# A new issue schedule for the selective-scan stage of a Mamba block, with its decay-share products moved behind the state transposes

## The chip, the cores and the metric

One core of a Trainium2 chip runs the whole kernel. The metric is device time in microseconds (us). The engines are TensorE (PE, matmuls and transposes), VectorE (DVE, elementwise work and the scan), ScalarE (ACT, activations and copies), GpSimd (POOL, elementwise work) and SyncE (SP, which issues the transfers). Each runs its own instructions in order, and they meet through semaphores.

## The reference

The kernel computes one adaLN block on x of shape (2, 4096, 256), in float32. A conditioning row gives six modulation vectors. Then:

```
h = layernorm(x) * (1 + ca) + sa
yf, yb = sigmoid(mamba(h)), sigmoid(mamba(h reversed in time))
x = x + ga * (layernorm(0.5 * (yf + yb)) + h)
x = x + gb * ffn(layernorm(x) * (1 + cb) + sb)

mamba: xi, z = split(h @ in_proj.T)              # 256 -> 2 x 512
       xi = silu(causal conv of 4 taps over time(xi) + b)
       dt, B, C = split(xi @ x_proj.T)           # 64, 16, 16
       dt = softplus(dt @ dt_w.T + dt_b)
       h_t = exp(dt * A) * h_{t-1} + dt * xi * B_t  # 16 states for each of 512 channels
       y = (sum over states of h_t * C_t + xi * D) * silu(z)
       return y @ out_proj.T                     # 512 -> 256
```

The ffn is a gated pair 256 -> 1024, two layers 1024 -> 1024 with gelu, and 1024 -> 256.

## The kernel before, in words

There are two stages. `mamba` runs both scans (first the backward pass, then the forward pass), and `ffn` (line 1481 on) joins the two results and runs the feed-forward layers. The change is in `mamba` alone.

**Chunks and units.** Time is cut into chunks of 512 steps. A pass has 16 chunks (8 for each of two batch rows, which alternate), and `NALL` is 32. Channels lie on the 128 partitions, four blocks of 128. One chunk is `NU` = 32 units: unit k is one of 16 states for two of the four channel blocks, units 0 to 15 for the first two blocks and 16 to 31 for the others. Each engine has a function `body(ch)` which walks k from 0 to 31. I call the work that an engine issues for one k its slot k, and the two halves of a slot g = 2k and 2k + 1. Every number in the schedule tables is such a g.

**The life of a unit.** ScalarE makes its decays exp(dt A) (`decay`, line 1126, one for each g, into one of three PSUM banks `DA`, which it may refill only when the scan three steps back is over). GpSimd makes dt·xi·B into a ring of four (`weigh_b`, 1283). VectorE scans (1400, two scans for a unit). ScalarE keeps the last state (`keep_state`, 1077). The state is then multiplied by C in slot k + 4: on GpSimd for the 12 units in `P_UNITS` (`weigh_c`, 1294), on VectorE for the other 20 (1408). VectorE takes C from PSUM bank 5, where TensorE has spread it over the partitions (`spread_c`, line 850, four transposes in slot k + 4, after the product before has freed the one bank). TensorE transposes and sums the result one slot later (`turn_h`, 868, four transposes for each g), and after unit 15 and 31 adds xi·D (`turn_skip`, 880, eight). `evacuate` (1099) copies the sum out to `acc`, and the first `turn_h` of the next half waits for that.

**Five units without GpSimd.** For the `A_UNITS` 19, 22, 25, 28 and 31, TensorE makes dt·xi·B itself (`fill_a`, 815): for unit k, the two products stand in slot k - 1, one in each half. ScalarE writes the decays of these units to `m_h`, not to PSUM.

**The other work** is laid between these by the tables of lines 43 to 78. `front` prepares the next chunk: two transposes of the normed x (`J_LN`), of which ScalarE makes hT (998) three halves later; the input products with hT (`J_X`, two halves each), the convolution (`J_CONV`, four halves each), the x_proj product (`J_B`), its part dbB, C (`J_C`, 783), dt (`J_DT`) and z (`J_Z`). ScalarE empties each of these: for J_DT the two instructions of lines 1048 and 1049 at g + 3. `tail` does the output product of the chunk before (`J_OUT`, 835, four halves each). Each of these jobs uses one of two PSUM banks, given by `BANK`, and waits until ScalarE or VectorE has emptied that bank's last job. `xi_silu` and `z_silu` (1060, 1087) need the silu table in ScalarE, and the next decay needs the exp table again. `EVAC` puts `evacuate` of the first half at g = 44. `AT_EXP` and `AT_LNP` are the two steps of softplus, `ADD_S` and `U_S` are GpSimd's dt and dt·xi, `AT_XD` is xi·D, and `AT_XN` is the norm of a later chunk (first pass alone). `FIRST_Z` is where the z products of the very first chunk stand in the prologue.

In the order listings below, a row L868 is half a `turn_h`, L850 a `spread_c`, L815 a `fill_a`, L880 half a `turn_skip`, L835 one step of a `J_OUT` job, L724 a transpose job, and L731 a step of any product job.

## Time and profile before

| | before |
|---|---|
| three runs, median (lowest to highest) | 4772.54 us (4768.95 to 4773.21) |
| the profiled execution's own time | 4772.54 us |
| its span, first to last instruction | 4770.7 us |
| mean granted TensorE clock | 0.983 |
| PE busy | 4480.1 us (94%) |
| DVE busy | 3893.8 us (82%) |
| POOL busy | 3318.6 us (70%) |
| ACT busy | 3109.8 us (65%) |

Busy time is the union of an engine's instructions. The span is 2 us short of the execution's time. The shares are averages over two stages that differ: the slices of the page show DVE at 9 tenths and POOL at 9 tenths up to about 3440 us, and PE alone at 9 after it, where the feed-forward stage runs. A row of a timeline gives start, duration, engine, line and tiles, and in brackets how long the engine was idle before it and who ended that idle time. Instructions of one engine overlap a little, so what one costs in a row of many is the distance from its start to the next start, not its duration.

### The profile page before, as it was taken

Reading aid. Unit: us, or ns where it says so; the run is one execution under the profiler, and the core shown is the slowest. Engines: PE = TensorE matmul, PEld = TensorE weight load, DVE = VectorE, ACT = ScalarE, POOL = GpSimd, SP = SyncE. Lnnn points to the kernel's source line nnn. Section 1 sums busy time; section 2 is a strip of 40 time slices with the busy share of each in tenths; the row PEclk is TensorE's granted clock in tenths of the full one; section 3 lists DMA queues with packets and bytes.
Section 4 is the critical chain, followed back from the end, with each engine's and each line's share of the span. In section 5 each row is a group of like instructions: output and inputs, shape, how many; then the busy total and the mean of one; then the engine's idle time right before and its main releaser. Section 6 shows DMA issues by size and latency. Waiting matters only on the chain. (4 is left out here: it accounts for less than half of the span.)

```text
span 4770.7 us, 67106 instructions
## 1 busy us (share of the span) xinstructions
PE 4480.1 (94%) x24932; PEld 3398.4 (71%) x24932; DVE 3893.8 (82%) x4126; ACT 3109.8 (65%) x5158; POOL 3318.6 (70%) x1559
## 2 busy tenths in 40 slices
PE   7899999999999899999999999998799999999999
PEld 3676666666666666677666676766688888888888
DVE  5999999999999999999999999999754544444442
ACT  6777777777777777777777777777444444444443
POOL 4999999999999999999999999999720000000000
PEclk9999999999999999999999999999899999999999
DMA  7544444444444444444444444445320111010100
GB/s 271 177 145 146 138 141 136 131 135 141 141 140 149 142 131 134 131 139 138 144 140 129 133 136 142 142 130 179 111 90 23 36 31 36 31 36 32 36 23 9
DMA packets 297736, 545.76 MB, mean 114 GB/s; under 512 B 101888, under 2 KB 186624, under 8 KB 262784
## 3 DMA queue, kind: packets, MB, share of 16 engines
q1 hardware_dynamic: 296512, 529.91, 35.6%
q10 hardware_dynamic: 896, 11.54, 0.7%
q8 instruction: 199, 3.26, 0.3%
q14 instruction: 129, 1.06, 0.1%
HBM read 502.77 MB, written 50.14 MB: 116 GB/s over the span
## 5 line engine op out<-in xcount | busy, mean ns | idle before, releaser
L1400 DVE TENSOR_TENSOR_SCAN m_h<-bank,m_state,m_dBx 128x512 f32<-128x512 f32 x1512 | 1840.0, 1263 | 35.9 <-ACT bank L1145 27.9
L868 PEld LDWEIGHTS bank<-ident,m_h 128*128 128x128 f32 x8192 | 981.9, 143 | 413.4 <-issue 345.0
L868 PE MATMUL bank<-ident,m_h 128*128 128x128 f32 x8192 | 1197.9, 276 | 11.9 <-DVE m_h L1408 11.7
L1283 POOL TENSOR_TENSOR m_dBx<-m_u,m_Bs 128x1024 f32<-128x1024 f32 x432 | 1016.0, 2375 | 0.9 <-DMA m_Bs<-b_dram 0.9
L1283 POOL TENSOR_TENSOR m_dBx<-u,m_Bs 128x1024 f32<-128x1024 f32 x432 | 1015.7, 2373 | 0.2 <-issue 0.2
L1294 POOL TENSOR_TENSOR m_h<-m_h,m_Cs 128x1024 f32<-128x1024 f32 x384 | 909.5, 2369 | 99.2 <-ACT m_state L1077 98.2
L1408 DVE TENSOR_TENSOR m_h<-m_h,bank 128x1024 f32<-128x1024 f32 x640 | 765.6, 1196 | 44.3 <-PE bank L850 44.0
L1145 ACT ACTIVATE bank<-m_dt,cols 128x512 f32<-128x512 f32 x864 | 584.7, 688 | 224.8 <-DVE m_h L1400 223.3
L1145 ACT ACTIVATE bank<-dt,cols 128x512 f32<-128x512 f32 x864 | 584.0, 688 | 189.2 <-DVE m_h L1400 186.9
L302 POOL TENSOR_TENSOR mvj<-mvj,norm_c 128x4 f32<-128x4 f32 x16 | 16.2, 1013 | 983.9 <-DVE mvj L263 983.9
L731 PE MATMUL bank<-hT,w_in 128*128 128x512 f32 x1024 | 542.6, 625 | 112.4 <-ACT hT L998 108.1
L850 PEld LDWEIGHTS bank<-ident,m_Ct 128*128 128x128 f32 x2560 | 304.7, 139 | 363.1 <-issue 228.6
L731 PE MATMUL bank<-xpre,diag 128*128 128x512 f32 x1024 | 514.8, 595 | 1.6 <-DVE m_z L1377 1.5
L850 PE MATMUL bank<-ident,m_Ct 128*128 128x128 f32 x2560 | 401.0, 280 | 89.0 <-DVE m_h L1408 87.6
L1588 PE MATMUL bank<-gb,h 128*128 128x512 f32 x2048 | 468.3, 390 | 0.0
L1588 PE MATMUL bank<-ga,h 128*128 128x512 f32 x2048 | 467.6, 389 | 0.0
L1588 PEld LDWEIGHTS bank<-ga,h 128*128 128x128 f32 x2048 | 384.4, 188 | 80.4
L1588 PEld LDWEIGHTS bank<-gb,h 128*128 128x128 f32 x2048 | 383.4, 188 | 78.8
L1726 DVE TENSOR_TENSOR ga<-raw,ga 128x512 fp32r<-128x512 f32 x256 | 177.7, 694 | 302.3 <-ACT raw L1663 300.9
L815 PE MATMUL bank<-m_dg,m_uT 128*128 128x128 f32 x2560 | 346.3, 278 | 22.0 <-DVE m_h L1400 18.6
L1400 DVE TENSOR_TENSOR_SCAN m_h<-m_h,m_state,bank 128x512 f32<-128x512 f32 x280 | 352.0, 1271 | 9.2 <-ACT bank L1145 2.3
L815 PEld LDWEIGHTS bank<-m_dg,m_uT 128*128 128x128 f32 x2560 | 317.3, 192 | 53.5 <-issue 41.0
(177 smaller groups left out, 5851.6 us busy)
## 6 DMA issues: line engine op xcount, KB each, us to landing
m_Bs<-b_dram SPq DMA_DIRECT2D x256, 1024.0 KB, 6.2
m_Cs<-c_dram SPq DMA_DIRECT2D x384, 256.0 KB, 3.6
m_dg<-d_dram SPq DMA_DIRECT2D x160, 256.0 KB, 3.9
xx<-in_x SPq DMA_DIRECT2D x16, 512.0 KB, 5.2
xn_dram<-xx SPq DMA_DIRECT2D x16, 512.0 KB, 4.5
yb_dram<-m_ysb SPq DMA_DIRECT2D x16, 512.0 KB, 5.1
xx<-xn_dram SPq DMA_DIRECT2D x16, 512.0 KB, 3.8
x_dram<-m_ysb SPq DMA_DIRECT2D x16, 512.0 KB, 5.0
```

The lines of the kernel that those rows point to most:

```text
L302: pool.tensor_tensor(mvj[:, :, 3], mvj[:, :, 2], norm_c[:, 1, :], ALU.pow).then_inc(S["join"], 1)
L731: mm = pe.matmul(FB[BANK[i]][0:rows, :], lhsT, rhs, start=(k == 0), stop=(k == kn - 1))
L815: mm = pe.matmul(DA[tile % NDA][:, s * P:(s + 1) * P], uT[:, s, m * P:(m + 1) * P], dg[:, n % NDG, s, :], start=True, stop=True)
L850: mm = pe.matmul(CB[:, t * P:(t + 1) * P], Ct[:, ch.batch, t, s:s + 1].broadcast_to((P, P)), ident[:, :], start=True, stop=True, is_transp ...
L868: mm = pe.matmul(YB[b][:, o:o + P], h[:, k % NH, m, tok:tok + P], ident[:, :], start=(s == 0 and o == 0), stop=False, is_transpose=True, s ...
L1145: act.activation(out, dt[ch.batch][:, m, :], ACT.Exp, scale=cols[:, ch.ps, col:col + 1]).then_inc(S["da"], 1)
L1283: pool.tensor_tensor(dBx[:, dbx_ring(ch, k) % NDBX, :, :], u[ch.batch][:, m, :], Bs[:, k // BP % 2, k % BP, :].unsqueeze(1).broadcast_to(( ...
L1294: pool.tensor_tensor(o, o, Cs[:, i % 2, :].unsqueeze(1).broadcast_to((P, 2, T)), ALU.mult).then_inc(S["weigh_p"], 1)
L1400: dve.tensor_tensor_scan(o, decays, share, initial, ALU.mult, ALU.add).then_inc(S["scan"], 1)
L1408: dve.tensor_tensor(o, o, CB[:, :].unsqueeze(1).broadcast_to((P, 2, T)), ALU.mult).then_inc(S["weigh_d"], 1)
L1588: return pe.matmul(out, lhsT, rhs, start=start, stop=stop)
L1726: dve.tensor_tensor(dst[:, 1], raw[:, j % XR, :], dst[:, 0].bitcast(F32), ALU.subtract).then_inc(S["lo"], 1)
```

## The change

It changes numbers in the tables, and the place of one call. In the body of TensorE, `fill_a` for half-slot g stood ahead of `turn_h`; it now stands behind `turn_h`, `turn_skip`, `tail`, `turn_y` and `turn_u` and ahead of `front`. The tables give new half-slots to the two transposes and four input products (they now stand apart, one product step in each half from 3 to 10), the convolutions, dt, z, y, the output products, B and C; new banks to a few jobs; another choice of the 12 `P_UNITS`; `z_silu` at 5 and 62 (it stood at 24 and 31, right behind `xi_silu`); and new places for softplus, dt, dt·xi, xi·D and the norm.

```diff
-AT = {J_LN: (0, 2), J_X: (1, 3, 9, 10), J_CONV: (13, 16, 20, 23), J_DT: (32, 35, 44, 49), J_Z: (51, 52, 56, 58),
-      J_Y: (45, 60, 14, 17), J_OUT: (31, 40), J_UT: (25, 26)}
+AT = {J_LN: (0, 1), J_X: (3, 5, 7, 9), J_CONV: (11, 16, 20, 24), J_DT: (35, 40, 43, 49), J_Z: (50, 52, 56, 57),
+      J_Y: (46, 47, 13, 17), J_OUT: (32, 38), J_UT: (26, 29)}
...
-AT_B, AT_C = 28, 36
+AT_B, AT_C = 29, 37
...
-BANK = (0, 1, 0, 1, 0, 1, 0, 1, 0, 1, 1, 1, 1, 0, 1, 0, 1, 0, 1, 1, 0, 1, 0, 0, 0, 0, 0, 0)
+BANK = (0, 1, 0, 1, 0, 1, 0, 1, 0, 1, 1, 1, 1, 1, 1, 0, 1, 0, 1, 1, 0, 1, 0, 0, 0, 1, 0, 0)
...
-FIRST_Z = (56, 58, 51, 37)
+FIRST_Z = (33, 46, 38, 52)
...
-P_UNITS = (2, 3, 5, 9, 13, 15, 16, 19, 20, 22, 23, 27)
+P_UNITS = (1, 5, 7, 9, 13, 15, 17, 18, 20, 21, 24, 26)
...
-AT_XI, AT_ZS = (24, 31), (24, 31)
-AT_XN = 17
-AT_EXP = (51, 56)
-AT_LNP = (51, 58)
+AT_XI, AT_ZS = (24, 31), (5, 62)
+AT_XN = 19
+AT_EXP = (48, 53)
+AT_LNP = (49, 54)
...
-AT_XD = (13, 16, 18, 21)
-ADD_S = (29, 0)
-U_S = (30, 10)
+AT_XD = (14, 15, 16, 18)
+ADD_S = (27, 2)
+U_S = (31, 6)
...
                     for b in range(2):
-                        fill_a(ch, 2 * k + b)
                         if done:
                             turn_h(*done, b)
...
                         for m in range(2):
                             turn_y(ch, g, m)
                             turn_u(ch, g, m)
+                        fill_a(ch, g)
                         if has(ch, 1):
                             front(ch.go(1), g)
```

Three places, as each engine issues them in an early chunk. First TensorE around the start of a chunk (slots 0 and 1), before:

```order
L850 MATMUL bank5<-ident,m_Ct 128x128 x4
L868 MATMUL bank6<-ident,m_h 128x128 x4
L724 MATMUL bank0<-ident,xx 128x128 x4
L868 MATMUL bank7<-ident,m_h 128x128 x4
L731 MATMUL bank0<-hT,w_in 128x512
L850 MATMUL bank5<-ident,m_Ct 128x128 x4
L868 MATMUL bank6<-ident,m_h 128x128 x4
L724 MATMUL bank1<-ident,xx 128x128 x4
L731 MATMUL bank0<-hT,w_in 128x512
L868 MATMUL bank7<-ident,m_h 128x128 x4
L731 MATMUL bank1<-hT,w_in 128x512
```

and after:

```order
L850 MATMUL bank5<-ident,m_Ct 128x128 x4
L868 MATMUL bank6<-ident,m_h 128x128 x4
L724 MATMUL bank0<-ident,xx 128x128 x4
L868 MATMUL bank7<-ident,m_h 128x128 x4
L724 MATMUL bank1<-ident,xx 128x128 x4
L850 MATMUL bank5<-ident,m_Ct 128x128 x4
L868 MATMUL bank6<-ident,m_h 128x128 x4
L868 MATMUL bank7<-ident,m_h 128x128 x4
L731 MATMUL bank0<-hT,w_in 128x512
```

The first product with hT stood one half behind the transpose that hT is made of; now it stands three halves behind, and the two transposes are neighbours.

Second, TensorE in slots 20 and 21, where the first half of a chunk's states ends (L880) and unit 22 gets its two L815. Before (slot 20 begins with the first row):

```order
L868 MATMUL bank6<-ident,m_h 128x128 x4
L835 MATMUL bank0<-m_w_out,m_z 128x256 x2
L868 MATMUL bank7<-ident,m_h 128x128 x4
L880 MATMUL bank6<-ident,m_xD 128x128 x4
L880 MATMUL bank7<-ident,m_xD 128x128 x4
L835 MATMUL bank0<-m_w_out,m_z 128x256 x2
L850 MATMUL bank5<-ident,m_Ct 128x128 x4
L815 MATMUL bank3<-m_dg,m_uT 128x128 x4
L868 MATMUL bank6<-ident,m_h 128x128 x4
L835 MATMUL bank0<-m_w_out,m_z 128x256 x2
L815 MATMUL bank4<-m_dg,m_uT 128x128 x4
```

and after:

```order
L850 MATMUL bank5<-ident,m_Ct 128x128 x4
L868 MATMUL bank6<-ident,m_h 128x128 x4
L835 MATMUL bank0<-m_w_out,m_z 128x256 x2
L731 MATMUL bank1<-m_dbB,m_w_dt 128x512
L868 MATMUL bank7<-ident,m_h 128x128 x4
L880 MATMUL bank6<-ident,m_xD 128x128 x4
L880 MATMUL bank7<-ident,m_xD 128x128 x4
L835 MATMUL bank0<-m_w_out,m_z 128x256 x2
L868 MATMUL bank6<-ident,m_h 128x128 x4
L815 MATMUL bank3<-m_dg,m_uT 128x128 x4
L868 MATMUL bank7<-ident,m_h 128x128 x4
L815 MATMUL bank4<-m_dg,m_uT 128x128 x4
```

A dt product has come in ahead of the L880, and the first L815 now stands behind the L868 that waits for `evacuate`. The spread of slot 21 has gone (unit 17 is GpSimd's now) and one of slot 20 has come.

Third, ScalarE from g = 61 over the end of a chunk, in the first fence before and in the second after; `m_h` marks the decays of unit 31, and the row of `bank4` behind the last `m_h` is the next chunk's first decay.

```order
L1145 ACTIVATE bank4<-m_dt1,cols 128x512 [waits scan]
L1145 ACTIVATE m_h<-m_dt1,cols 128x512 [waits turned]
L1026 COPY m_z<-bank1 128x512 [waits fill1]
L1077 COPY m_state<-m_h 128x4 [waits scan]
L1145 ACTIVATE m_h<-m_dt1,cols 128x512
L1145 ACTIVATE bank4<-dt0,cols 128x512 [waits scan,dt_done]
```

```order
L1145 ACTIVATE bank4<-m_dt1,cols 128x512 [waits scan]
L1026 COPY m_z<-bank1 128x512 [waits fill1]
L1145 ACTIVATE m_h<-m_dt1,cols 128x512 [waits turned]
L1087 ACT_TABLE_LOAD [waits drain1]
L1087 ACTIVATE m_z<-m_z 128x1024 [waits drain0]
L1077 COPY m_state<-m_h 128x4 [waits scan]
L1145 ACT_TABLE_LOAD
L1145 ACTIVATE m_h<-m_dt1,cols 128x512
L1145 ACTIVATE bank4<-dt0,cols 128x512 [waits scan,dt_done]
```

Between the two decays of unit 31 there now stand a silu and two table loads, behind a copy of the last z product.

## Rows read from the trace of the kernel before

**Rows 1.** The page: the span.
```profile
span 4770.7 us, 67106 instructions
```

**Rows 2.** Windows of one period, first and second pass: window, length, busy time (instructions).
```profile
1138.18:1243.71 105.53, 98.14 (x582) 70.92 (x581) 102.52 (x96) 79.60 (x136) 101.63 (x48) 0.98 0.45 138
2536.38:2639.92 103.54, 97.27 (x581) 70.81 (x580) 100.99 (x89) 77.81 (x132) 99.98 (x44) 0.98 0.44 136
```

**Rows 3.** Timeline of DVE over that first period: rows with idle time ahead.
```profile
1171.77 1.28 DVE L1400 TENSOR_TENSOR_SCAN m_h<-bank,m_state,m_dBx 128x512 f32<-128x512 f32 x1 [0.48 <-ACT bank L1145]
...
1183.99 2.46 DVE L1400 TENSOR_TENSOR_SCAN m_h<-bank,m_state,m_dBx 128x512 f32<-128x512 f32 x2 [0.52 <-ACT bank L1145]
...
1204.58 1.22 DVE L1408 TENSOR_TENSOR m_h<-m_h,bank 128x1024 f32<-128x1024 f32 x1 [0.46 <-PE bank L850]
...
1243.71 1.22 DVE L1408 TENSOR_TENSOR m_h<-m_h,bank 128x1024 f32<-128x1024 f32 x1 [1.35 <-PE bank L850]
```

**Rows 4.** Timeline of PE at the start of the next chunk.
```profile
1235.80 1.73 PE L731 MATMUL bank<-hT,w_in 128*128 128x512 f32 x2 [2.51 <-ACT hT L998]
```

**Rows 5.** Windows: just behind that wait, and ahead of it (clock third from the end).
```profile
1235.80:1239.90 4.10, 4.08 (x14) 2.76 (x14) 4.10 (x4) 1.12 (x2) 4.10 (x3) 0.58 0.00 0
1220.00:1232.00 12.00, 12.00 (x88) 9.88 (x87) 11.98 (x12) 7.46 (x14) 12.00 (x6) 1.00 0.91 251
```

**Rows 6.** Timeline of ACT around the first xi and z silu (g = 24).
```profile
1166.43 1.28 ACT L1060 ACT_TABLE_LOAD   x1
1167.72 1.06 ACT L1060 ACTIVATE m_xi<-m_u 128x1024 f32<-128x1024 f32 x1
1168.69 1.04 ACT L1087 ACTIVATE m_z<-m_z 128x1024 f32<-128x1024 f32 x1
1169.75 1.28 ACT L1145 ACT_TABLE_LOAD   x1
1171.04 1.30 ACT L1145 ACTIVATE bank<-dt,cols 128x512 f32<-128x512 f32 x2
```

**Rows 7.** Timeline of DVE in slots 17 to 19.
```profile
1187.48 4.80 DVE L1400 TENSOR_TENSOR_SCAN m_h<-bank,m_state,m_dBx 128x512 f32<-128x512 f32 x4
1192.20 1.19 DVE L1408 TENSOR_TENSOR m_h<-m_h,bank 128x1024 f32<-128x1024 f32 x1
1193.31 2.50 DVE L1400 TENSOR_TENSOR_SCAN m_h<-m_h,m_state,bank 128x512 f32<-128x512 f32 x2
```

**Rows 8.** Timeline of PE in slots 17 to 23.
```profile
1190.14 1.12 PE L731 MATMUL bank<-m_dbB,m_w_dt 64*128 64x512 f32 x2
1191.19 0.65 PE L850 MATMUL bank<-ident,m_Ct 128*128 128x128 f32 x4
...
1197.31 1.04 PE L880 MATMUL bank<-ident,m_xD 128*128 128x128 f32 x8
1198.18 1.03 PE L835 MATMUL bank<-m_w_out,m_z 128*128 128x256 f32 x4
1199.05 0.60 PE L850 MATMUL bank<-ident,m_Ct 128*128 128x128 f32 x4
1199.48 1.06 PE L815 MATMUL bank<-m_dg,m_uT 128*128 128x128 f32 x8
1200.38 0.60 PE L868 MATMUL bank<-ident,m_h 128*128 128x128 f32 x4
...
1203.87 0.60 PE L850 MATMUL bank<-ident,m_Ct 128*128 128x128 f32 x4
```

**Rows 9.** Timeline of ACT: a dt job, `evacuate`, and the last z copy of a chunk.
```profile
1187.05 0.69 ACT L1048 ACTIVATE m_u<-bank,cols 128x512 f32<-128x512 f32 x1 [0.77 <-PE bank L731]
1187.64 0.68 ACT L1049 ACTIVATE m_dt<-bank,cols 128x512 f32<-128x512 f32 x1
...
1198.38 1.07 ACT L1099 COPY m_acc<-bank 128x512 f32<-128x512 f32 x2
...
1227.17 0.58 ACT L1026 COPY m_z<-bank 128x512 f32<-128x512 f32 x1 [1.21 <-PE bank L731]
```

**Rows 10.** Timeline of ACT: the last copy of the prologue.
```profile
79.98 0.58 ACT L1026 COPY m_z<-bank 128x512 f32<-128x512 f32 x1 [2.02 <-PE bank L731]
```

## The prediction, as it was made before the changed kernel ran

> **What bounds the kernel now.** I read the windows of one period first. In the first pass a chunk takes 105.53 us and VectorE is busy for 102.52 of them; in the second it takes 103.54 and VectorE is busy for 100.99 [rows 2]. So VectorE paces the scan stage and stands still for 3.01 and 2.55 us per chunk. GpSimd comes next with 101.63 and 99.98 us, TensorE with about 98. Every microsecond that VectorE waits is a microsecond of the whole; nothing else is. The feed-forward stage behind it is not touched. So the question is only: which of VectorE's waits go, and which come?
>
> The timeline of VectorE gives its waits in a period: 0.48 and 0.52 us for decays from ScalarE, 0.46 and 1.35 us for a spread C from TensorE [rows 3]. They add to 2.81; the other 0.2 us are gaps of 0.15 and less. The 1.35 us has its cause in TensorE at the start of the chunk: there it waits 2.51 us for hT [rows 4], and behind that its granted clock is 0.58, near the level of 1.2 GHz, over 4.1 us, while it was 1.00 (2.4 GHz) before [rows 5]. The 0.48 and 0.52 stand behind the two places where ScalarE does an xi silu and a z silu between two table loads: from 1166.43 to 1171.04, 4.61 us without a decay [rows 6].
>
> Prices per piece, as distances between starts, from here on. A unit on VectorE: four scans take 4.72 us (1187.48 to 1192.20), a pair 2.36; a product with C 1.11 (to 1193.31) [rows 7]. So a slot takes 3.47 us with a product and 2.36 without, where unit k - 4 belongs to GpSimd. On TensorE [rows 8]: a dt product 1.05, a skip pair 0.87, an output step 0.87, a group of four transposes (spread or state) 0.43, a fill 0.90. A spread that starts at 1203.87 lets VectorE's product start at 1204.58 [rows 3, 8], so a result arrives 0.28 us behind its 0.43 us. I take 0.87 for an input, convolution, B or z step as well, as for the output step.
>
> **What goes.** hT is now asked for three halves behind its transposes. ScalarE makes it within about one slot, so the 2.51 us wait and most of the slow stretch behind it should go, and with them the 1.35 us (1.14 in the second pass). The silus are parted: the window at g = 24 and 31 shrinks by one silu, 0.97 us (1168.69 less 1167.72), to 3.64 us [rows 6]. With the decay on both sides that is some 5.0 us from the scan that releases the decay ahead to the next decay. In that time VectorE has three scans (3.54) and the products that lie between. At g = 31 there are two (5.76), so the 0.52 goes. At g = 24 only one remains, since unit 7 is now GpSimd's (4.65): I keep 0.38 us there. So 0.48 + 0.52 + 0.46 + 1.35 of the old waits go or change their place.
>
> **What comes, first: slots 16 to 22.** TensorE's work per slot under the new tables, in us: slot 16 (spread, two state groups, B, two output steps) 3.90; slot 17 (states, two output steps, dt) 3.66; slot 18 (spread, states, two fills, C at an estimated 0.33) 3.43; slot 19 (states, two output steps) 2.61; slot 20 (spread, states, two output steps, dt, skip) 4.96. With 0.1 us until it starts, the skip is over at 0.1 + 3.90 + 3.66 + 3.43 + 2.61 + 4.96 - 0.87 (an output step stands behind it) = 17.8. The dt product of slot 20 ends 1.30 earlier, at 16.5. ScalarE empties it in 1.15 us (two instructions of 0.69 and 0.68 that overlap [rows 9]), makes a decay of unit 22 (0.6), and only then does `evacuate`, 1.07 us: 16.5 + 1.15 + 0.65 + 1.07 = 19.4. The first state group of unit 16 waits for that; then comes the first fill for unit 22, which has been put behind it: 19.4 + 0.05 + 0.43 + 0.90 + 0.28 = 21.0. VectorE's demand, from the same zero (the end of slot 15): slots 16, 18 and 20 at 3.47, 17, 19 and 21 at 2.36, and 0.05 for the longer scans of an A unit, 17.6. It is late itself in slots 18 and 19 by an estimated 0.45 (TensorE enters slot 18 1.8 us late, and spread and fills follow). So at 18.0 it wants unit 22 and gets it at 21.0: a wait of **3.0 us**. Another 0.33 follows at slot 23, since ScalarE sits on the next dt product. In the kernel before, the same fill stood ahead of the state group and at 1199.48 [rows 8], its dt product came a slot later, and there was no such wait but 0.46 us.
>
> **What comes, second: the end of the chunk.** The z silu at g = 62 stands between the decays of unit 31, behind the copy of the last z step, which ScalarE gets only when TensorE has done it (it waits 1.21 us for such a copy now [rows 9]). From VectorE's end of slot 27: TensorE does slot 28 (two state groups and three z steps, 3.48) and the first half of slot 29 (spread, state, z step, 1.73), so with 0.1 + 0.15 the copy starts at 5.5 and ends at 6.0; decay 0.6; load 1.28, silu 1.06, load 1.28, keep 0.1; decay 0.7: 11.0. VectorE wants that decay at slot 28 (2.4) + slot 29 (3.5) + slot 30 (2.4) + one scan (1.2) = 9.5 to 9.6. A wait of **1.4 us**. The z silu at g = 5 has two products and three scans beside it (5.76 against 5.0) and costs nothing.
>
> On this place a rule of the Trainium skill bears. The trace has four loads of 1.28 us in both silu windows, and the silu starts 1.29 us after the load does [rows 6]. The Trainium skill, page "ScalarE: Activation LUTs", section "What ACT_TABLE_LOAD costs", says that a switch of sets costs about 2.66 us, a drain of 1.38 us besides the load. By that the two loads at g = 62 would cost 2.8 us more; rows 6 show nothing of such a drain, and the sum goes by the rows.
>
> **What costs nothing.** GpSimd's count of operations is unchanged (12 C products, 27 dBx, 4 others). Summed slot by slot at 2.3 us each against VectorE's slots, its lag swings over about 6 us, and the ring of four dBx covers that; it has 3.9 us of idle time per period as it is [rows 2], and more in a longer one. If that cover failed, a wait of up to one operation, 2.3 us, per chunk would come. The loads of B and C are issued in the old order, each at least a slot ahead. ScalarE's work grows by four table loads, 5.1 us on 79.60 [rows 2], hidden except where counted. The prologue should gain: the last z copies, for which ScalarE waits until 79.98 [rows 10], now stand earlier; 2 us there, and 2 more in the first chunk, where hT was late.
>
> **The sum.** New waits per chunk: 0.38 + 0.45 + 3.0 + 0.33 + 1.4 = 5.56. Against 3.01 that is +2.55 in the first pass, against 2.55 it is +3.01 in the second. With 14 and 15 chunks (the first, the last and the one between the passes aside): 36 + 45 = 81. Less 4 for the start: +77. The profiled execution took 4772.54 us, 1.8 more than its span [rows 1], and is the median of the runs, so 4772.5 + 77 = 4849. I forecast **4848 us**. Bounds of the 3.0: none if TensorE can work ahead in slots 13 to 16 (then it is the old 0.46), and 3.7 if it enters slot 16 0.7 us late. Bounds of the 1.4: 0 (the copy is ready as ScalarE comes) and 2.0 (two loads and a silu less one scan and a decay). Its own range is 4805 to 4885.
>
> **The rivals.**
> - *The old waits go and the new ones are covered.* TensorE has only some 92 us of work at full clock per chunk, so it may be ahead enough that unit 22 costs what it does now, and the z silu falls in a gap. Then VectorE's waits shrink to about 0.4 us plus 0.2: 4772.5 - 14 x 2.4 - 15 x 1.95 - 4 = 4706 us. It speaks for this that 1.35 + 0.48 + 0.52 us have causes that the change plainly removes. Against it: between slot 16 and slot 20 TensorE has 18.56 us of work and VectorE 15.2, whatever came before. It decides at a unit-22 wait under about 1 us.
> - *The two cancel.* If the unit-22 wait is 1.5 and the one at g = 62 is 0.4, the sum per chunk is 3.1 us: 4772.5 + 14 x 0.05 + 15 x 0.5 - 4 = 4777 us.
> - *A table switch costs a second time its load.* If ScalarE had to stand still behind each load as long as the load takes, 1.28 us [rows 6], two of these at g = 62 would come on top: 29 x 2.6 = 74 us more, 4922 us. Rows 6 speak against it, since the silu starts 0.01 us behind the load. (This is the drain of the section named above.)
>
> **How the numbers follow.** The forecast has a chance of 0.68, the first rival 0.18, the second 0.11, the last 0.03. The range that leaves out no more than 2 in 10 reaches down to 4735, where a partial gain lies, and up to 4885; the forecast's own is 4805 to 4885. This kernel's runs can tell 0.2% (about 10 us) from no change. Faster than that: the first rival and a part of the second, 0.20. Within it: 0.07. Slower: 0.73.
>
> **What the profile after would show.** Right: TensorE's product L731 with hT waits for nothing at slot 1 and its clock stays at 1.00 through slots 0 to 3 or falls only behind the idle time of slot 31; VectorE's scans of unit 22 wait some 3 us for L815, the second scan of unit 31 over 1 us for L1145; the period is 108.1 in the first pass and 106.6 in the second. Wrong: no wait on L815 over 1 us, or periods at or under 105 and 103; or a wait on GpSimd (L1283), which I exclude.

## The result, and the profile after

The changed kernel takes 4888.58 us (median, 4886.26 to 4889.17), the kernel before 4772.88 us in the same rounds (4768.95 to 4779.73). The ratio is 1.024, 95% interval 1.0222 to 1.0257: slower, by 116 us where I had 77. My range ended 3.6 us too low. One execution of the variant with the z silus back at 24 and 31, below, took 13187 us against 4871 to 4873 in its other three; I have no cause for it, and the ratios leave slow executions out.

The page of the changed kernel, the span:

```profile
span 4885.3 us, 67229 instructions
```

The windows of one period in the first and in the second pass, to be held against [rows 2] (window, length, busy time of PE, PEld, DVE, ACT, POOL, granted clock):

```profile
1045.95:1155.02 109.07, 98.88 (x580) 70.30 (x580) 102.59 (x97) 85.18 (x140) 101.75 (x48) 0.98 0.45 134
2562.64:2670.13 107.49, 98.53 (x580) 70.65 (x580) 101.02 (x89) 83.07 (x136) 100.00 (x44) 0.98 0.43 131
```

VectorE and GpSimd are busy for what they were, within 0.2 us per period, and TensorE for 0.7 and 1.3 us more. The periods are 3.54 and 3.95 us longer, and VectorE stands still for all of it: 109.07 - 102.59 = 6.48 us where it was 3.01, and 107.49 - 101.02 = 6.47 where it was 2.55. ScalarE's 85.18 us against 79.60 hold the four added table loads (4 x 1.28 = 5.12).

The timeline of VectorE over that first period, all rows with more than 0.2 us of idle time ahead (in brackets, with what ended it). Of [rows 3] only the 0.48 is left:

```profile
1091.16 1.28 DVE L1400 TENSOR_TENSOR_SCAN m_h<-bank,m_state,m_dBx 128x512 f32<-128x512 f32 x1 [0.48 <-ACT bank L1145]
...
1111.38 1.22 DVE L1408 TENSOR_TENSOR m_h<-m_h,bank 128x1024 f32<-128x1024 f32 x1 [0.31 <-PE bank L850]
...
1124.28 2.58 DVE L1400 TENSOR_TENSOR_SCAN m_h<-m_h,m_state,bank 128x512 f32<-128x512 f32 x2 [3.13 <-ACT bank L1145]
...
1128.54 1.28 DVE L1400 TENSOR_TENSOR_SCAN m_h<-bank,m_state,m_dBx 128x512 f32<-128x512 f32 x1 [0.51 <-ACT bank L1145]
...
1151.90 1.25 DVE L1400 TENSOR_TENSOR_SCAN m_h<-m_h,m_state,bank 128x512 f32<-128x512 f32 x1
1155.02 1.28 DVE L1400 TENSOR_TENSOR_SCAN m_h<-m_h,m_state,bank 128x512 f32<-128x512 f32 x1 [1.87 <-ACT m_h L1145]
```

They add to 6.30 us. Two of the five make 5.0 of it: unit 22, and the second scan of unit 31.

For unit 22, the timeline of TensorE around the fill:

```profile
1118.54 1.12 PE L731 MATMUL bank<-m_dbB,m_w_dt 64*128 64x512 f32 x2
1119.60 0.66 PE L868 MATMUL bank<-ident,m_h 128*128 128x128 f32 x4
1120.09 1.04 PE L880 MATMUL bank<-ident,m_xD 128*128 128x128 f32 x8
1120.96 1.03 PE L835 MATMUL bank<-m_w_out,m_z 128*128 128x256 f32 x4
1122.60 0.66 PE L868 MATMUL bank<-ident,m_h 128*128 128x128 f32 x4 [0.60 <-ACT m_acc L1099]
1123.09 1.06 PE L815 MATMUL bank<-m_dg,m_uT 128*128 128x128 f32 x8
```

and the timeline of ScalarE beside it:

```profile
1119.70 0.69 ACT L1048 ACTIVATE u<-bank,cols 128x512 f32<-128x512 f32 x1 [2.48 <-PE bank L731]
1120.29 0.68 ACT L1049 ACTIVATE dt<-bank,cols 128x512 f32<-128x512 f32 x1
1120.86 0.72 ACT L1145 ACTIVATE m_h<-m_dt,cols 128x512 f32<-128x512 f32 x1
1121.47 1.07 ACT L1099 COPY m_acc<-bank 128x512 f32<-128x512 f32 x2
...
1122.90 0.75 ACT L1145 ACTIVATE m_h<-m_dt,cols 128x512 f32<-128x512 f32 x1
1123.52 0.72 ACT L1145 ACTIVATE bank<-m_dt,cols 128x512 f32<-128x512 f32 x1
```

This is the chain of the forecast, link by link: dt product, two instructions that empty it, one decay, `evacuate`, state group, fill, scan. From the end of the dt product (1119.60) to the scan (1124.28) it takes 4.68 us; I had 4.5. VectorE's row names ScalarE's decay as what ended the 3.13 us. That decay, of a bank, starts at 1123.52 and belongs to unit 23. The two of unit 22 stand in `m_h` and start at 1120.86 and 1122.90, and its first scan needs only the first of them. The fill of TensorE, which ends at about 1124, is what was last; the experiment that moves it shows this. Where a wait is for several semaphores, the name in the bracket is a first guess.

For unit 31, the timeline of ScalarE:

```profile
1149.29 0.59 ACT L1026 COPY m_z<-bank 128x512 f32<-128x512 f32 x1 [1.24 <-PE bank L731]
1149.77 0.72 ACT L1145 ACTIVATE m_h<-m_dt,cols 128x512 f32<-128x512 f32 x1
1150.51 1.28 ACT L1087 ACT_TABLE_LOAD   x1
1151.81 1.06 ACT L1087 ACTIVATE m_z<-m_z 128x1024 f32<-128x1024 f32 x1
1152.77 0.18 ACT L1077 COPY m_state<-m_h 128x4 f32<-128x4 f32 x1
1152.97 1.28 ACT L1145 ACT_TABLE_LOAD   x1
1154.26 0.72 ACT L1145 ACTIVATE m_h<-m_dt,cols 128x512 f32<-128x512 f32 x1
```

The copy waits 1.24 us for TensorE's z product, the silu and its two loads follow between the two decays, and VectorE's second scan starts when the second decay is there. Each switch costs its load of 1.28 us and 0.01 to 0.02 us, nothing more. The Trainium skill, "ScalarE: Activation LUTs", section "What ACT_TABLE_LOAD costs", puts a switch at about 2.66 us, 1.38 of them a drain; by that figure this wait would be some 4.6 us (an estimate: 1.87 and two drains of 1.38), and it is 1.87. On the load's own length, 1283 ns, page and trace agree.

The old cause that should go has gone. In the kernel before, the waits of TensorE have 64 for hT, 108.1 us in all; in the changed kernel there is one, of 4.1 us. But a slow clock around the chunk's start stays, since TensorE now stands idle until VectorE has done the product behind its late scan. Waits of TensorE over the execution, then its timeline at the chunk's end, then the window behind it (clock third from the end; 0.60 is near the lower of the two levels, 1.2 GHz):

```profile
PE bank L850 <- DVE m_h L1408: 219.1, 189, 4.3
...
PE bank L731 <- ACT hT L998: 4.1, 1, 4.1
```

```profile
1157.46 0.65 PE L850 MATMUL bank<-ident,m_Ct 128*128 128x128 f32 x4 [3.61 <-DVE m_h L1408]
```

```profile
1159.00:1163.00 4.00, 3.80 (x22) 3.40 (x21) 4.00 (x4) 3.25 (x6) 4.00 (x2) 0.60 0.00 0
```

At the end of some chunks, of the 11th and 12th for example, the clock is at 1.00 over the same stretch, and these chunks take 109.08 and 109.07 us like the others. So in the changed kernel the slow stretch costs nothing.

### The profile page after: what moved, and what is told of

It reads as the page before. It is cut to its first block and busy times, and to the rows that moved or that the text cites. A ratio compares the mean times of both kernels' runs of the same rounds, so it can differ in the third digit from the quotient of the medians.

```text
span 4885.3 us, 67229 instructions
## 1 busy us (share of the span) xinstructions
PE 4500.2 (92%) x24932; PEld 3377.8 (69%) x24932; DVE 3896.9 (80%) x4126; ACT 3277.3 (67%) x5281; POOL 3321.8 (68%) x1559
## 5 line engine op out<-in xcount | busy, mean ns | idle before, releaser
L868 PEld LDWEIGHTS bank<-ident,m_h 128*128 128x128 f32 x8192 | 982.6, 144 | 627.4 <-issue 373.8
L868 PE MATMUL bank<-ident,m_h 128*128 128x128 f32 x8192 | 1246.8, 279 | 117.2 <-DVE m_h L1408 84.7
L1408 DVE TENSOR_TENSOR m_h<-m_h,bank 128x1024 f32<-128x1024 f32 x640 | 765.1, 1195 | 14.6 <-PE bank L850 14.4
L850 PE MATMUL bank<-ident,m_Ct 128*128 128x128 f32 x2560 | 411.3, 285 | 221.2 <-DVE m_h L1408 219.1
L731 PE MATMUL bank<-hT,w_in 128*128 128x512 f32 x1024 | 522.4, 599 | 7.8 <-ACT hT L998 4.1
L815 PE MATMUL bank<-m_dg,m_uT 128*128 128x128 f32 x2560 | 340.3, 276 | 0.0
L815 PEld LDWEIGHTS bank<-m_dg,m_uT 128*128 128x128 f32 x2560 | 313.3, 193 | 0.0
```

The source lines that it names most:

```text
L731: mm = pe.matmul(FB[BANK[i]][0:rows, :], lhsT, rhs, start=(k == 0), stop=(k == kn - 1))
L815: mm = pe.matmul(DA[tile % NDA][:, s * P:(s + 1) * P], uT[:, s, m * P:(m + 1) * P], dg[:, n % NDG, s, :], start=True, stop=True)
L850: mm = pe.matmul(CB[:, t * P:(t + 1) * P], Ct[:, ch.batch, t, s:s + 1].broadcast_to((P, P)), ident[:, :], start=True, stop=True, is_transp ...
L868: mm = pe.matmul(YB[b][:, o:o + P], h[:, k % NH, m, tok:tok + P], ident[:, :], start=(s == 0 and o == 0), stop=False, is_transpose=True, s ...
L1408: dve.tensor_tensor(o, o, CB[:, :].unsqueeze(1).broadcast_to((P, 2, T)), ALU.mult).then_inc(S["weigh_d"], 1)
```

## Where the 116 us are

In the timeline of VectorE each chunk has 20 products with C (L1408). The distance from the last of one chunk to the last of the next, counted over the whole scan stage in both traces, gives this (means where several chunks stand together):

```
chunks                      before    after    difference, sum
start, to the first product  96.58    85.95    -10.6
1                            98.43   104.24     +5.8
2                           103.16   107.41     +4.3
3 to 14   (12, mean)        105.31   109.09    +45.3
15 to 17  (3, mean)         105.11   109.11    +12.0
18                          103.97   106.14     +2.2
19 to 31  (13, mean)        103.27   107.51    +55.1
32                          100.71   102.79     +2.1
sum                                           +116.1
```

The changed kernel is very regular: 109.06 to 109.08 in ten of the first twelve steady chunks. The kernel before is not: its chunks 19 to 31 lie between 102.26 and 105.82. The one period that I had read in each pass (105.53 and 103.54) was a slow one, by 0.22 and 0.27 us against the mean.

The trace shows why the kernel before is uneven. TensorE waits 2.50 to 2.72 us for hT at the end of each steady chunk but the last, but the granted clock behind that stop is about 0.6 in some chunks and 1.00 in others. This is the end of chunk 8, a fast one of 104.09 us, in the timeline of TensorE and in the window behind the wait, to be held against [rows 4] and [rows 5]:

```profile
920.49 1.10 PE L731 MATMUL bank<-hT,w_in 128*128 128x512 f32 x2 [2.51 <-ACT hT L998]
```

```profile
920.49:924.49 4.00, 3.02 (x16) 2.01 (x17) 4.00 (x4) 1.91 (x4) 4.00 (x3) 1.00 0.01 2
```

The stop is the same 2.51 us, the clock is 1.00 where it was 0.58, and VectorE does not wait for the spread at all. Over the 24 steady chunks with this stop the two go together without exception: in the 15 where the clock over the next four us is 0.57 to 0.66, VectorE waits 0.95 to 2.53 us for the spread, and in the other 9, at 1.00, it doesn't wait for it. So it is the slow clock behind the stop, and not the stop alone, that cost VectorE the 1.35 us of [rows 3]. It did so in 10 of the 12 steady chunks of the first pass and in only 5 of the 13 of the second, where the forecast took one in every chunk.

## Experiments

Each time is compared with the kernel before on the same chip, whose medians lay between 4772.88 and 4783.06 us; so each result stands as a ratio. Between variants of the changed kernel I also compare the spans of the profiled executions (4885.3 us for the changed kernel itself), since their differences agree with the waits counted over 31 chunks.

**Undoing the fill's new place.**

```diff
                     for b in range(2):
+                        fill_a(ch, 2 * k + b)
                         if done:
...
                             turn_u(ch, g, m)
-                        fill_a(ch, g)
```

> The changed kernel with the one call moved back: fill_a stands ahead of turn_h again. Theory A (VectorE's 3.13 us wait at unit 22 ends with the first fill L815, which stands behind the state group that waits for evacuate): the fill can start when the output step of slot 20 ends, at 1121.83 in the trace of the changed kernel, instead of 1123.09, so the wait shrinks by 1.26 to about 1.9 us; over some 30 chunks that is 38 us, 4851 us. The other waits of a chunk (1.87, 0.48, 0.31, 0.51) stay. Rival C (the wait is ScalarE's, as the row's releaser L1145 says, a decay late behind the added table loads): moving TensorE's fill changes nothing, 4888 us. Rival D (moving the call was a gain somewhere else, as the fills no longer wait for a scan): slower than 4889 us.

Measured: 4860.86 us, ratio 1.0164 (1.0147 to 1.0181); span 4858.0, 27 us less. The timeline of VectorE at unit 22 and behind it:

```profile
1114.43 2.58 DVE L1400 TENSOR_TENSOR_SCAN m_h<-m_h,m_state,bank 128x512 f32<-128x512 f32 x2 [2.01 <-PE bank L815]
1119.13 1.28 DVE L1400 TENSOR_TENSOR_SCAN m_h<-bank,m_state,m_dBx 128x512 f32<-128x512 f32 x1 [0.94 <-ACT bank L1145]
```

The wait falls by 1.12 us, and its name is now TensorE's fill. 0.43 of it comes back at the next decay, which ScalarE makes behind the dt step: VectorE arrives there earlier and ScalarE doesn't. So the fill's place has a net price of 0.7 us per chunk in the changed kernel.

**Undoing the dt step's new place** (on the changed kernel; the step's bank goes with it).

```diff
-AT = {..., J_DT: (35, 40, 43, 49), ...
+AT = {..., J_DT: (35, 44, 43, 49), ...
-BANK = (0, 1, 0, 1, 0, 1, 0, 1, 0, 1, 1, 1, 1, 1, 1, ...
+BANK = (0, 1, 0, 1, 0, 1, 0, 1, 0, 1, 1, 1, 0, 1, 1, ...
```

> The changed kernel with the second dt product at half-slot 44, bank 0, instead of 40, bank 1. Theory A: TensorE reaches the skip 1.05 us earlier and ScalarE has no dt to empty ahead of evacuate, so the state group of unit 16 starts at about 1121.15 instead of 1122.60, and VectorE's wait at unit 22 falls from 3.13 to about 1.7 us; x 30 = 43 us, 4846 us; the 0.5 us wait behind it may stay or grow to 1. Rival C (late decays): the number of ScalarE's instructions ahead of these decays falls by two, 1.15 us, so it would fall by 1.15 or so as well, to about 4854 us; this run alone does not part the two. Rival E (it is the other choice of GpSimd's units): no change, 4888 us.

Measured: 4861.52 us, 1.0165 (1.0148 to 1.0182); span 4857.3, 28 us less.

```profile
1113.29 2.58 DVE L1400 TENSOR_TENSOR_SCAN m_h<-m_h,m_state,bank 128x512 f32<-128x512 f32 x2 [1.62 <-ACT bank L1145]
...
1122.27 1.28 DVE L1400 TENSOR_TENSOR_SCAN m_h<-bank,m_state,m_dBx 128x512 f32<-128x512 f32 x1 [0.55 <-ACT bank L1145]
```

The wait at unit 22 is halved, the 0.51 behind it stays, and the moved step brings a 0.55 of its own. Net 0.96 us per chunk, or 30 us over 31.

**Both at once.**

> The changed kernel with both the call of fill_a back and the second dt product at 44. Theory: the two causes of the unit-22 wait add up, since the fill then follows the output step directly and that step comes 1.05 us earlier: the wait falls from 3.13 to 0.8 us (0.9 with the gap seen in the run with the call back), but the waits for decays behind the dt jobs of ScalarE (0.5 to 0.9 us each, two of them) stay: some 60 to 68 us less than the changed kernel, a ratio to before of 1.010. Rival: they do not add (one wait for evacuate lies under both), 40 us less, 1.016.

Measured: 4845.48 us, 1.0131 (1.0114 to 1.0148); span 4843.8, 41.5 us less. At unit 22 VectorE waits 0.81 us for L815, and behind the two dt steps 0.94 and 0.55. So the chain holds in both its links: `evacuate` is late because a dt product stands ahead of it, and the fill is late because it stands behind the group that waits for `evacuate`. What the dt product costs on TensorE (1.05 us) and what its emptying costs on ScalarE (1.15) went together in this experiment; they weren't tried apart.

**The z silus elsewhere, on the changed kernel.**

```diff
-AT_XI, AT_ZS = (24, 31), (5, 62)
+AT_XI, AT_ZS = (24, 31), (5, 9)
```

> The changed kernel with the second z silu at 9 instead of 62. Theory: the window of two table loads then stands where VectorE has three scans and two products (5.76 us against some 5.0), and the 1.87 us wait for L1145 at the second scan of unit 31 goes: 30 x 1.87 = 56 us, 4833 us; waits at unit 22 unchanged at 3.13. Rival: any place of a silu of its own costs about the same, because VectorE has only three decays in hand: the wait moves to slot 5 and the time stays at 4889 us. Rival 2: without the wait at the chunk's end TensorE has less time to catch up, and something between comes, about 4860 us.

Measured: 4889.08 us, 1.0224 (1.0207 to 1.0241); span 4887.2, 2 us more. The gain didn't come. The 1.87 at unit 31 is gone, and a wait at slot 6 has taken its place in most chunks. The timeline of ScalarE in one of these:

```profile
1163.02 1.28 ACT L1087 ACT_TABLE_LOAD   x1
...
1165.39 1.28 ACT L1145 ACT_TABLE_LOAD   x1
...
1169.12 1.06 ACT L1099 COPY m_acc<-bank 128x512 f32<-128x512 f32 x2
```

of TensorE:

```profile
1170.23 0.66 PE L868 MATMUL bank<-ident,m_h 128*128 128x128 f32 x4 [2.14 <-ACT m_acc L1099]
...
1172.98 1.76 PE L731 MATMUL bank<-xpre,diag 128*128 128x512 f32 x2
1174.57 0.60 PE L850 MATMUL bank<-ident,m_Ct 128*128 128x128 f32 x4
```

and of VectorE:

```profile
1175.28 1.22 DVE L1408 TENSOR_TENSOR m_h<-m_h,bank 128x1024 f32<-128x1024 f32 x1 [1.66 <-PE bank L850]
```

No decay is late here. What is late is `evacuate`, which stands behind the window in ScalarE's queue, and TensorE waits 2.14 us for it. But that isn't the whole of it: in another chunk TensorE waits the same 2.14 us, and VectorE doesn't wait at slot 6. TensorE's row there, then the windows behind the two waits (the chunk without, then the chunk with VectorE's wait):

```profile
845.32 0.66 PE L868 MATMUL bank<-ident,m_h 128*128 128x128 f32 x4 [2.14 <-ACT m_acc L1099]
```

```profile
845.32:849.32 4.00, 4.00 (x22) 2.70 (x23) 4.00 (x8) 2.90 (x7) 4.00 (x3) 1.00 0.32 96
1170.23:1174.23 4.00, 4.00 (x12) 2.33 (x13) 3.40 (x7) 2.33 (x5) 4.00 (x3) 0.60 0.33 90
```

The granted clock is 1.00 in the one and 0.60 in the other, and TensorE does 22 instructions against 12 in the same 4 us. In the first pass VectorE waits 1.65 us in 9 of the 12 steady chunks, at clocks of 0.57 to 0.67, and not at all in the 3 at 1.00. In the second pass it waits 2.96 us behind a slow clock and 1.28 behind a fast one. So the silu window stops TensorE, and the slow clock that may follow the stop makes most of the price. I had weighed a silu window only against the decays in hand; it holds up all that ScalarE does for TensorE too.

**The z silus back beside the xi silus, on the changed kernel.**

```diff
-AT_XI, AT_ZS = (24, 31), (5, 62)
+AT_XI, AT_ZS = (24, 31), (24, 31)
```

> The changed kernel with only the z silus back beside the xi silus (at g = 24 and 31). Theory: a silu window costs wherever it stands, by its length less the VectorE work beside it. The wait of the second scan of unit 31 goes (1.87 us, 29 times: -54 us), but both windows are 0.97 us longer again: at g = 24, where one product stands beside it, 0.48 becomes 1.45 (+28 us), at g = 31 some 0.5 comes (+14 us). Sum -12 us: ratio to the kernel before 1.0218, the changed kernel having 1.024. Rival 1: the two parts are worth what they cost alone on the kernel before (+97 us there), so -97 us, ratio 1.004. Rival 2: the windows at g = 24 and 31 have room, only the 1.87 goes: -54 us, ratio 1.013.

Measured: 4872.78 us, 1.0199 (1.0178 to 1.0219); span 4870.9, 14 us less. In each chunk:

```profile
1196.02 1.28 DVE L1400 TENSOR_TENSOR_SCAN m_h<-bank,m_state,m_dBx 128x512 f32<-128x512 f32 x1 [1.43 <-ACT bank L1145]
...
1208.58 2.46 DVE L1400 TENSOR_TENSOR_SCAN m_h<-bank,m_state,m_dBx 128x512 f32<-128x512 f32 x2 [0.86 <-ACT bank L1145]
```

The 1.87 goes, 0.95 and 0.86 come: the first rival (-97 us) and the second (-54 us) are both out. The wait at g = 24 came as worked out (1.45 expected); at g = 31 it is 0.86 instead of 0.5. The 0.31 of slot 18 is gone as well.

**The layer norm and input steps alone, on the kernel before.**

```diff
-AT = {J_LN: (0, 2), J_X: (1, 3, 9, 10), ...
+AT = {J_LN: (0, 1), J_X: (3, 5, 7, 9), ...
```

> The kernel before with only the two transposes and four input products at their new half-slots (0, 1 and 3, 5, 7, 9). Theory: this is the part of the change that pays. TensorE's waits of 2.51 and 0.87 us for hT and the stretch at a clock of 0.58 go, and with them VectorE's 1.35 (first pass) and 1.14 us (second pass): 16 x 1.35 + 15 x 1.14 = 39 us less, 4734 us. Rival: VectorE then meets GpSimd, which is busy for 101.6 of 105.5 us: less than half of it, 4755 us or more. Rival 2: the clock falls in another idle stretch and nothing is won, 4772 us.

Measured: 4741.99 us, 0.9916 (0.99 to 0.9933), 41 us faster. The waits of VectorE left in a chunk are 0.48 (0.34 in some), 0.52 and 0.46 us; the 1.35 us are gone. The steady chunks take 104.08 to 104.70 us in the first pass and 102.27 to 102.92 in the second, without the uneven ones of before. TensorE still stands idle for 2.85 us at a chunk's end and its clock still falls behind that in many chunks, but VectorE no longer waits for the spread there. This part does what the forecast said of it, and it is the part that makes a kernel faster than both. (The 41 us are by the ratio; the two profiled executions, on different chips, are 31.6 us apart.)

**The z silus alone, on the kernel before.**

```diff
-AT_XI, AT_ZS = (24, 31), (24, 31)
+AT_XI, AT_ZS = (24, 31), (5, 62)
```

> The kernel before with only the z silus at 5 and 62, as in the change. Theory: the two waits behind xi silu (0.48 and 0.52 us, 0.30 and 0.45 in the second pass) go, and a wait for the second decay of unit 31 comes; by the trace of before the z copy ends at 1227.65, so two loads and a silu bring that decay at 1232.0 and VectorE wants it at 1231.8 (a gate stands between its two scans there): 0.3 us. Net 0.5 us less per chunk, 15 us, a ratio of 0.997. Rival: parting the silus is what cost the 1.87 us of the changed kernel whatever stands around it: 1 us more per chunk, a ratio of 1.006.

Measured: 4880.05 us, 1.0202 (1.0185 to 1.0219), 97 us slower where a small gain was expected: a plain miss. The timeline of TensorE at the start of a chunk:

```profile
1050.00 1.38 PE L731 MATMUL bank<-hT,w_in 128*128 128x512 f32 x2 [2.88 <-ACT hT L998]
```

of ScalarE:

```profile
1055.98 0.59 ACT L1010 COPY xpre<-bank 128x512 f32<-128x512 f32 x1 [1.12 <-PE bank L731]
1056.58 1.28 ACT L1087 ACT_TABLE_LOAD   x1
1057.88 1.06 ACT L1087 ACTIVATE m_z<-m_z 128x1024 f32<-128x1024 f32 x1
1058.95 1.28 ACT L1145 ACT_TABLE_LOAD   x1
1060.25 0.69 ACT L1145 ACTIVATE bank<-m_dt,cols 128x512 f32<-128x512 f32 x1
```

and of VectorE:

```profile
1057.79 1.22 DVE L1408 TENSOR_TENSOR m_h<-m_h,bank 128x1024 f32<-128x1024 f32 x1 [1.21 <-PE bank L850]
1061.07 2.46 DVE L1400 TENSOR_TENSOR_SCAN m_h<-bank,m_state,m_dBx 128x512 f32<-128x512 f32 x2 [2.06 <-ACT bank L1145]
```

The window stands behind a copy whose product waited for hT, so it opens late, and three decays in hand aren't enough: 2.06 us, beside the 1.21 that the late hT costs in this chunk. The wait behind the window (2.06 or 1.96 in most chunks) is there also in the 4 steady chunks of the first pass that have no wait for the spread. In some chunks its bracket names GpSimd, but ScalarE's decay is the later one: in one of them it ends at 1167.58, and the scan starts at 1167.72. And where the silus left, little was won: the 0.48 at g = 24 goes, but the 0.52 at g = 31 stays in most chunks, and 0.17 and another 0.46 follow.

**Both: layer norm and input steps, and the z silus at 5 and 9, on the kernel before.**

> The kernel before with the new half-slots of the transposes and input products, and the z silus at 5 and 9. Theory: on top of what the first part gave (a ratio of 0.992) the waits of 0.48 and 0.52 us go, 1.0 and 0.75 us per chunk, 27 us: a ratio of 0.986. What cost the changed kernel with (5, 9) its gain was the copy of the third input product behind the silu window, for which the convolution at 11 waited; here the convolution starts at 13, a slot later, and has 2 us more. Rival: the same wait comes here too (1.7 to 3.0 us per chunk there), and the ratio is 1.00 or more.

Measured: 4832.28 us, 1.0102 (1.0085 to 1.0119). Against 0.9916 with the steps alone, the two added windows cost 90 us, though hT is no longer late. The waits lie at slots 8 to 11 now (0.38, 0.91 and 1.52 us in one chunk), and the 0.52, 0.46, 0.17, 0.46 of the run before stand there too. So it was not the late hT alone: neither pair of places that I tried, 5 and 62 or 5 and 9, has room for two further windows in this kernel. The Trainium skill, "ScalarE: Activation LUTs", section "Table sets: the hidden batching unit", gives the rule: "Batch activation calls by **set**, not by function." Here the runs agree: with the z silus parted from the xi silus, the kernel is 90 and 97 us slower.

**The fill's call alone, on the kernel before.**

> The kernel before with only the call of fill_a moved behind the transposes, the skip and the output step. Theory: at unit 22 the first fill starts behind a state group that waits for evacuate and an output step, and ends at about 1202.0 where VectorE wants it at 1201.54, and the second at 1204.2 for 1203.2: some 1.3 us per chunk and a little at the other four units, 1.0 to 1.8 us, 30 to 55 us, a ratio of 1.006 to 1.012. Rival: the fills of the other units wait less for their scans (TensorE waits 0.46 us there now), and this repays it: a ratio of 1.000.

Measured: 4814.39 us, 1.0066 (1.0049 to 1.0083), 31 us slower. In each steady chunk VectorE waits 0.35, 0.29 and 0.88 us for L815, the 0.46 for the spread at slot 21 goes, and another 0.47 comes, 1.5 us more in all. The wait for the spread at the chunk's end, which comes and goes with the clock, stands in 3 of the 12 steady chunks of the first pass here instead of 10, and in 10 of the 13 of the second instead of 5. So part of any difference between two such kernels is how often the clock falls.

**The units that GpSimd multiplies with C, alone, on the kernel before.**

```diff
-P_UNITS = (2, 3, 5, 9, 13, 15, 16, 19, 20, 22, 23, 27)
+P_UNITS = (1, 5, 7, 9, 13, 15, 17, 18, 20, 21, 24, 26)
```

> The kernel before with only the new list of units whose product with C GpSimd does. Theory: unit 7 has gone to GpSimd, so the silu window at g = 24 has one VectorE product less beside it: 4.61 us of window and its decays are 6.0 us against 4.65, so the 0.48 grows to about 1.35 (+25 us), and the chunk between the passes, where GpSimd builds the diagonals, gets the 8 us longer that it is in the changed kernel: +33 us in all, ratio 1.007. Rival 1: only work of the same size changes its unit, no wait changes: 0.999 to 1.001. Rival 2: only the chunk between the passes grows, +8 us: 1.0017, and the period stays 105.5 and 103.5.

Measured: 4819.04 us, 1.009 (1.0073 to 1.0107). The wait behind the window at g = 24:

```profile
1179.23 1.28 DVE L1400 TENSOR_TENSOR_SCAN m_h<-bank,m_state,m_dBx 128x512 f32<-128x512 f32 x1 [1.43 <-ACT bank L1145]
```

It was 0.48 [rows 3]; 1.35 was expected. Others changed as well: 0.46 behind g = 31 stays, 0.31, 0.36 and 0.39 come behind it, and 0.47 ahead of the chunk's end. The wait for the spread at the chunk's end is in none of the 12 steady chunks of the first pass any more. The list had no place in my sum but this one; alone it costs 41 us.

**The first chunk's z steps, on top of the layer norm and input steps.**

```diff
-FIRST_Z = (56, 58, 51, 37)
+FIRST_Z = (33, 46, 38, 52)
```

> The kernel before with the new places of the layer norm and input steps, as in the run that was 41 us faster, and with the new places of the first chunk's z steps. Theory: the first scan starts some 2 to 6 us earlier, as ScalarE no longer waits for the prologue's last z copies, and GpSimd's products take part of it back: -3 us, ratio 0.9910 (0.9916 without it). Rival: all of it is lost to GpSimd in the first chunk, ratio 0.9916.

Measured: 4736.5 us, 0.9915 (0.9898 to 0.9931). The interval can't tell it from the 0.9916 without this edit; whether the start gains 3 us is open. It is the fastest kernel of the study, faster than both by more than its interval.

**Three parts undone at once: the fill, the dt step, the z silus.**

> The changed kernel with three parts undone at once: the fill's call ahead of the state groups, the dt step at 44, the z silus at 24 and 31. The run with the first two undone had 1.0131 and waits of 0.81, 0.94, 0.55, 1.86, 0.48 and 0.31 us per chunk. Theory: the 1.86 goes and about 1.5 comes at the longer windows: 4.6 us of waits, ratio 1.011. Rival: the z silus are worth the 97 us here that their move cost on the kernel before: ratio 0.993, and with it faster than the kernel before.

Measured: 4832.82 us, 1.0117 (1.01 to 1.0134); span 4831.0, 54 us less than the changed kernel. VectorE waits 1.42, 0.86, 0.81, 0.95 and 0.55 us in a chunk, 4.6 in all, as expected (1.011). With 107.19 and 105.61 us per chunk against 105.31 and 103.27 before, 12 and 13 steady chunks alone give 53 of the 55 us by which it is behind the kernel before. By the places of these waits, what is left of the change is slower through its windows at g = 24 and 31, its fill and its dt steps; this is read from the trace and not tried.

The parts alone sum to -41 + 97 + 31 + 41 = +128 us, near the 116 of the whole, but that is by chance. The new z silus cost 97 us alone and 14 (by the spans) in the changed kernel: with the new list of units the old place costs 1.43 + 0.86 there against 0.48 + 0.52, so leaving it is worth 1.3 us more per chunk. Over 29 chunks that is 38 of the 83 us; the rest isn't taken apart. The parts also share waits: both the new input steps and the new list take away the first pass's wait at the chunk's end. The new places of the convolutions, the dt and z steps but for the one above, the output products, softplus, xi·D and the norm were never tried alone.

## Why the prediction was wrong in its sum, and where its mechanism held

- *hT comes in time, the 1.35 goes.* Right in the mechanism: once in the whole execution TensorE waits for hT, and this part alone is worth -41 us. Right, too, is that the clock still falls behind the idle end of a chunk (0.60 in the window above). Wrong was to take the 1.35 and the 1.14 as a price of every chunk: they stand only where the clock had fallen, in 5 of the 13 steady chunks of the second pass.
- *Unit 22 waits for the fill.* Right in mechanism and size: 3.0 predicted, 3.13 measured, and the two experiments that cut the chain at the fill and at the dt step took 1.12 and 1.51 us out of it, 2.32 together. That two thirds, not all, of each reached the time is the 0.43 and the 0.55 that come back behind the dt steps.
- *The z silu at g = 62.* Right in mechanism, small by 0.47: 1.4 predicted, 1.87 measured. The copy starts 5.58 us behind VectorE's end of slot 27 (1143.71), as worked out (5.5). The rest of the chain takes 5.73 us to the scan instead of 5.5, since a decay ahead of the load takes 0.74, not 0.6, and the keep 0.2, not 0.1; and VectorE wants its decay 0.1 sooner.
- *Slots 18 and 19*: 0.45 predicted, 0.31. *g = 24*: 0.38, measured 0.48. *Slot 23*: 0.33, measured 0.51.
- *The z silu at g = 5 costs nothing.* There is no wait at that place in the changed kernel. In ScalarE's timeline the window opens there at 1162.83, behind both hT (the second at 1160.78), and `evacuate` follows only at 1174.74. So the number was right, but partly by luck: my working looked at the decays and not at these two. Where `evacuate` came behind a window, with the z silu at 9, it cost up to 2.96 us in a chunk, and where the second hT came late ahead of it, in the kernel before, 2.06.
- *GpSimd's new units cost nothing but at g = 24.* Right of GpSimd itself: VectorE's waits for its dBx are 8.1 us in the whole changed kernel, in 4 places. Wrong of the rest: where VectorE's own products lie matters beyond g = 24, and the list alone costs 41 us on the kernel before. My working had slots 16 to 22 and the chunk's end, and left the rest of the chunk out.
- *The start.* -4 predicted; the start and the first chunk together are -10.6 + 5.8 = -4.8.

The step that failed is the sum: its terms for the new waits, and the old pace that they were held against. New waits per chunk were put at 5.56, and VectorE's idle time is 6.48. The largest of the terms put too low is the 1.4 at unit 31, which measured 1.87. The 0.92 us are 0.47 (unit 31), 0.18 (slot 23), 0.13 (unit 22), 0.10 (g = 24), less 0.14 (slot 18), and 0.18 of small gaps, of which I had allowed none for the new kernel while my 3.01 and 2.55 for the old one held them. Over 29 chunks that is 27 us. The period of the kernel before was read from one slow chunk in each pass: 14 x 0.22 + 15 x 0.27 = 7 us. The chunk between the passes and the last were left out: the three around the change of pass are 4.0 us longer on average, and the last is 2.1. Less 0.8 for the start: 27 + 7 + 6 - 1 = 39, the distance from 77 to 116. These are differences of the two traces, rounded, and no other wait is needed to reach it. Most of the small terms lay on the same side, and the range had been set by the two large ones alone: both came in within their own bounds (0.5 to 3.7, and 0 to 2.0), and the total still fell outside.

The first rival would have been right if TensorE could work ahead; it couldn't, as the 3.13 us show. The second failed with it. The third, in which ScalarE stands still behind each table load, is out: 0.02 us from the end of a load to the next instruction.

## What to carry to other kernels

When you price a pause of an engine, list everything that it does in that stretch for every other engine: here a window of 3.7 us was cheap for the decays and dear for the copies that TensorE waited for. Count small gaps on both sides of a sum alike, and take the old pace as a mean over many periods, not from one; where periods of the same work differ, look for what differs between them before you price it. When a change holds many edits, try the large ones alone on the kernel before: the one good edit here (41 us) was buried under three that together cost more.

## What the runs showed that I had not expected

- Cutting the two silu windows into four costs two loads of 1.28 us for each silu moved, and 90 to 97 us over the execution in the kernel before, against a ScalarE that is busy for only 79.60 of 105.53 us [rows 2]. An engine with a quarter of its time free had no stretch of 3.7 us free at the places tried there.
- The same stop of TensorE can be free or dear. Behind 2.51 us for hT and behind 2.14 us for `evacuate` the granted clock was near 0.6 in some chunks and 1.00 in others, and VectorE waited for the spread in the first pass only where it was slow. In the kernel before, the price of the stop was nothing in one case and 0.95 to 2.53 us in the other, and this made its chunks uneven. What decides between the two was not tried.
- In the changed kernel TensorE's clock was 0.60 over 4.0 us behind a stop of 3.61 us, and VectorE's waits show no cost of it: in the period shown, the first wait behind a chunk's start is the 0.48 at g = 24. With hT in time, the slow stretch is covered.
- The bracket of a wait can name an instruction that the waiting one doesn't need: 3.13 us were put down to a decay of ScalarE for the next unit. Moving only TensorE's fill changed both the length and the name.
